# Expert weights fetched per sorted tile, causal masks added by VectorE, and new instruction orders

### Which function is being tuned?

```python
scores = jnp.einsum('bqhd,bkhd->bhqk', q, k) / jnp.sqrt(jnp.float32(D))
scores = jnp.where(causal, scores, jnp.float32(-1e+30))
p = jax.nn.softmax(scores, axis=-1)
...
expert_idx = jnp.argmax(logits, axis=-1)
for e in range(E):                                  # E = 4
    gv = h @ expert_wv[e]                           # 128 -> 2 * 512
    gate_raw, value = jnp.split(gv, 2, axis=-1)
    y = gate_raw * jax.nn.sigmoid(gate_raw) * value @ expert_proj[e]   # 512 -> 128
    out = out + jnp.where((expert_idx == e)[..., None], y, 0.0)
```

### What was edited?

It has three parts. First, the expert weights no longer stay in SBUF: they lie in DRAM as one row of 1536 floats per partition and expert, and SyncE fetches a 786 KB slot for each sorted tile into one of four slots. With the weights as the stationary operand in four pieces, gate and value come out transposed, so that the `turn` step (four transposes and a copy) goes, and TensorE no longer loads the expert indices into registers. Second, the mask matmul of the exps goes; a new VectorE step adds the mask to the diagonal squares in the bank, and ScalarE waits for it. Third, the lists of steps have new orders.

```diff
+                def load_experts(a, b):                        # SyncE
+                    for j in range(a, b):
+                        if j >= SLOTS:
+                            sp.wait_ge(down_psum, count(i, DENSE["down_psum"], j - SLOTS + 1))
+                        elif prv is not None:
+                            sp.wait_ge(down_psum, count(prv, DENSE["down_psum"], SORTED))
+                        if j == 0:
+                            sp.wait_ge(placed, count(i, AHEAD["placed"], 1))
+                        chosen = sp.value_load(expert_i[0:1, j:j + 1], min_val=0, max_val=EXPERTS - 1)
+                        sp.dma_start(wexp[:, j % SLOTS, :], experts[bass.ds(chosen, 1), :, :].rearrange(
+                            "a p f -> p (a f)")).then_inc(slot_loaded[j % SLOTS], 16)
...
                     load_sorted()
+                    load_experts(0, SLOTS)
...
                     shift_rows()
+                if i is not None:
+                    load_experts(SLOTS, SORTED)
...
-                    for j in range(SORTED):                    # TensorE, sort
-                        expert[j] = pe.value_load(expert_i[0:1, j:j + 1], min_val=0, max_val=EXPERTS - 1)
...
-                    mm(ps[:, GATE_BANK[j % 2], :], hsT[:, tile(j)],
-                       wgv[:, bass.ds(expert[j], 1), 0:DFF].rearrange("c a f -> c (a f)"),
-                       start=True, stop=True).then_inc(gate_psum, 1)
+                    for c in range(CHUNKS):
+                        ins = mm(ps[:, GATE_BANK[j % 2], tile(c)], wexp[:, j % SLOTS, tile(c)], hsT[:, tile(j)],
+                                 start=True, stop=True)
+                    ins.then_inc(gate_psum, 1)
...
-                def turn(j):
-                    pe.wait_ge(moe_y, count(i, DENSE["moe_y"], j + 1))
-                    for c in range(CHUNKS):
-                        ins = tr(ps[:, GATE_BANK[j % 2], tile(c)], ym[:, j % 2, tile(c)], idn)
-                    ins.then_inc(yT_psum, 1)
...
                     for h in range(h0, h0 + k):                # TensorE, exps
                         o = (h - h0) * wd
-                        mm(ps[:, b, o:o + wd], kst[0:SHIFT_ROW + PARTS, h, tile(j)],
-                           qst[0:SHIFT_ROW + PARTS, h, j * P:T], start=True, stop=False)
-                        ins = mm(ps[:, b, o:o + P], ident_b[:, :], low_b[:, :], start=False, stop=True)
+                        ins = mm(ps[:, b, o:o + wd], kst[0:SHIFT_ROW + PARTS, h, tile(j)],
+                                 qst[0:SHIFT_ROW + PARTS, h, j * P:T], start=True, stop=True)
                     ins.then_inc(bst_psum, 1)
...
+                def mask(u):                                   # VectorE
+                    j, h, k = EXP_UNITS[u]
+                    wd = T - P * j
+                    dve.wait_ge(bst_psum, count(nxt, AHEAD["bst_psum"], u + 1))
+                    square = ps[:, 5 + u % 2, 0:k * wd].rearrange("p (k w) -> p k w", w=wd)[:, :, 0:P]
+                    v.tensor_tensor(square, square, low_b[:, :].unsqueeze(1).to_broadcast([P, k, P]),
+                                    ALU.add).then_inc(masked, 1)
...
-                    act.wait_ge(bst_psum, count(nxt, AHEAD["bst_psum"], u + 1))
+                    act.wait_ge(masked, count(nxt, AHEAD["masked"], u + 1))
```

More of the change, by code:

```diff
@@ L27 @@
 QBLOCK = 16
+SLOTS = 4
+WROW = 2 * DFF + CHUNKS * C
 FLASH = 64
@@ L110 @@
 )
-PREP_LOADS = 30
+PREP_LOADS = 28
 BLEND_STEPS = 37
@@ L148 @@
[L148 to L152, removed]
@@ L163 @@
[L163 to L167, removed]
@@ L168 @@
[L168 to L177, removed]
@@ L178 @@
-        ("exps", 39), ("transpose_hq", 2), ("exps", 40), ("attend", 3, 0), ("exps", 41), ("exps", 42),
-        ("transpose_hq", 3), ("attend", 3, 1), ("exps", 43), ("down1",), ("attend", 3, 2), ("attend", 3, 3),
+        ("kq", 0), ("kq", 1), ("divide", 0), ("scores", 0, 0), ("scores", 0, 1), ("divide", 1), ("scores", 0,
+        2), ("divide", 2), ("scores", 0, 3), ("divide", 3), ("v", 0), ("join",), ("project_y",), ("kq", 2),
+        ("project_v",), ("scores", 1, 0), ("scores", 1, 1), ("v", 1), ("scores", 1, 2), ("scores", 1, 3),
@@ new lines @@
+        ("z", 0), ("transpose3",), ("kq", 3), ("scores", 2, 0), ("route",), ("v", 2), ("scores", 2, 1),
+        ("rank",), ("scores", 2, 2), ("scores", 2, 3), ("z", 1), ("kq", 4), ("v", 3), ("transpose2",),
+        ("row_max", 0), ("row_max", 1), ("keys1",), ("row_max", 2), ("scores", 3, 0), ("queries1",),
+        ("row_max", 3), ("row_max", 4), ("values1",), ("row_max", 5), ("scores", 3, 1), ("scores1", 0),
+        ("row_max", 6), ("row_max", 7), ("scores1", 1), ("row_max", 8), ("scores1", 2), ("row_max", 9),
@@ new lines @@
+        ("row_max", 10), ("scores1", 3), ("scores1", 4), ("row_max", 11), ("row_max", 12), ("scores1", 5),
+        ("scores1", 6), ("scores1", 7), ("scores", 3, 2), ("row_max", 13), ("z", 2), ("row_max", 14),
+        ("row_max", 15), ("row_max", 16), ("row_max", 17), ("v", 4), ("scores", 3, 3), ("row_max", 18),
+        ("row_max", 19), ("kq", 5), ("row_max", 20), ("scores", 4, 0), ("row_max", 21), ("scores", 4, 1),
+        ("scores", 4, 2), ("row_max", 22), ("z", 3), ("scores", 4, 3), ("row_max", 23), ("kq", 6), ("row_max",
@@ new lines @@
+        24), ("row_max", 25), ("scores", 5, 0), ("v", 5), ("row_max", 26), ("scores", 5, 1), ("row_max", 27),
+        ("row_max", 28), ("probs_T1", 0, 0), ("scores", 5, 2), ("row_max", 29), ("probs_T1", 0, 1), ("z", 4),
+        ("probs_T1", 0, 2), ("row_max", 30), ("row_max", 31), ("scores", 5, 3), ("row_max", 32), ("probs_T1",
+        0, 3), ("row_max", 33), ("kq", 7), ("v", 6), ("scores", 6, 0), ("mix1", 0), ("scores", 6, 1),
+        ("probs_T1", 1, 0), ("row_max", 34), ("row_max", 35), ("scores", 6, 2), ("scores", 6, 3), ("z", 5),
@@ new lines @@
+        ("scores", 7, 0), ("row_max", 36), ("probs_T1", 1, 1), ("row_max", 37), ("v", 7), ("row_max", 38),
+        ("probs_T1", 1, 2), ("scores", 7, 1), ("row_max", 39), ("row_max", 40), ("probs_T1", 1, 3), ("scores",
+        7, 2), ("scores", 7, 3), ("z", 6), ("row_max", 41), ("mix1", 1), ("row_max", 42), ("row_max", 43),
+        ("z", 7), ("project1",), ("sort",), ("shift_rows",), ("ao",), ("exps", 0), ("exps", 1), ("gate", 0),
+        ("value", 0), ("exps", 2), ("exps", 3), ("gate", 1), ("transpose_xq",), ("exps", 4), ("exps", 5),
@@ new lines @@
+        ("value", 1), ("exps", 6), ("transpose1",), ("gate1", 0), ("exps", 7), ("exps", 8), ("down", 0),
+        ("attend", 0, 0), ("attend", 0, 1), ("exps", 9), ("exps", 10), ("up1", 0), ("gate", 2), ("attend", 0,
+        2), ("attend", 0, 3), ("exps", 11), ("exps", 12), ("value", 2), ("project", 0), ("down", 1), ("exps",
+        13), ("exps", 14), ("gate1", 1), ("gate", 3), ("exps", 15), ("exps", 16), ("value", 3), ("down", 2),
+        ("exps", 17), ("exps", 18), ("attend", 1, 0), ("exps", 19), ("exps", 20), ("gate", 4), ("attend", 1,
@@ new lines @@
+        1), ("exps", 21), ("up1", 1), ("value", 4), ("exps", 22), ("attend", 1, 2), ("exps", 23), ("attend",
+        1, 3), ("exps", 24), ("exps", 25), ("down", 3), ("gate", 5), ("transpose_hq", 0), ("exps", 26),
+        ("exps", 27), ("project", 1), ("value", 5), ("gate1", 2), ("down", 4), ("exps", 28), ("up1", 2),
+        ("gate", 6), ("exps", 29), ("attend", 2, 0), ("transpose_hq", 1), ("exps", 30), ("value", 6), ("exps",
+        31), ("gate1", 3), ("attend", 2, 1), ("exps", 32), ("up1", 3), ("down", 5), ("attend", 2, 2), ("exps",
@@ L180 @@
+        33), ("down", 6), ("exps", 34), ("exps", 35), ("attend", 2, 3), ("exps", 36), ("transpose_hq", 2),
+        ("exps", 37), ("turn_x",), ("exps", 38), ("exps", 39), ("transpose_hq", 3), ("exps", 40), ("exps",
+        41), ("attend", 3, 0), ("attend", 3, 1), ("exps", 42), ("exps", 43), ("down1",), ("attend", 3, 2),
+        ("attend", 3, 3),
     ],
     dve=[
-        ("divide", 0), ("divide", 1), ("scores", 0, 0), ("divide", 2), ("scores", 0, 1), ("divide", 3),
-        ("take_over",), ("scores", 0, 2), ("scores", 0, 3), ("project_y",), ("begin",), ("ln3_stats",),
@@ L207 @@
-        ("round_h", 3, 1), ("round_h", 3, 2), ("split", 1), ("down1",),
+        ("place",), ("scores", 2, 2), ("scores", 2, 3), ("ln2_root",), ("ln2_apply",), ("norm", 2),
+        ("row_max", 0), ("row_max", 1), ("row_max", 2), ("row_max", 3), ("scores", 3, 0), ("values1",),
+        ("row_max", 4), ("row_max", 5), ("row_max", 6), ("row_max", 7), ("row_max", 8), ("row_max", 9),
+        ("row_max", 10), ("row_max", 11), ("row_max", 12), ("block_max1", 0), ("block_max1", 1),
+        ("running_max1",), ("scores", 3, 1), ("scores", 3, 2), ("row_max", 13), ("row_max", 14), ("row_max",
@@ new lines @@
+        15), ("row_max", 16), ("shift1", 3), ("row_max", 17), ("sum1", 0), ("sum1", 1), ("sum1", 2), ("sum1",
+        3), ("scores", 3, 3), ("row_max", 18), ("norm", 3), ("row_max", 19), ("scores", 4, 0), ("row_max",
```

(91 more changed lines are left out.)

73 lines of the change are left out of this document (16 added, 57 removed), and 18 rows, old and new, of the table act.

### Where does the old version spend its time?

One profiled execution on the slowest core, in us unless ns is written; L12 is line 12 of the kernel. 1 busy time (PEld: TensorE's weight loads), 2 busy tenths in 40 slices (PEclk: granted clock), 3 DMA queues, 4 the chain that ended last, 5 costly groups with the idle time before them and its releaser, 6 DMA issues.

```text
span 3378.3 us, 51928 instructions
## 1 busy us (share of the span) xinstructions
PE 2893.4 (86%) x17423; PEld 1612.7 (48%) x17423; DVE 2296.7 (68%) x7719; ACT 1738.4 (51%) x4252; POOL 870.8 (26%) x1140
## 2 busy tenths in 40 slices
PE   1589899898989899898989989898988989899854
PEld 1145455454645455463545545454554545454432
DVE  5565777767677777768777676776767677755442
ACT  1255555565555556555555555554555555455521
POOL 0010222323231232323122232312223232222323
PEclk7699899899989989999999999898999999899965
DMA  4130303020020303012030301103030110300000
GB/s 108 23 47 8 49 2 59 2 40 20 15 45 2 58 2 47 13 21 39 2 58 2 47 13 26 34 5 55 2 47 13 26 33 7 50 2 21 1 12 3
DMA packets 112907, 89.32 MB, mean 26 GB/s; under 512 B 11202, under 2 KB 107268, under 8 KB 112644
## 3 DMA queue, kind: packets, MB, share of 16 engines
q1 hardware_dynamic: 93956, 70.25, 13.1%
q0 software_dynamic: 4096, 8.40, 1.1%
q10 hardware_dynamic: 14592, 7.34, 0.8%
HBM read 27.05 MB, written 16.19 MB: 13 GB/s over the span
## 4 chain that ended last, share of the span: by engine, by line
PE 56%; DVE 13%; issue 8%; POOL 8%; DMA 7%; ACT 4%; SPq 4%; POOLq 0%; DVEq 0%; ACTq 0%
PE ps L1589 6%; PE ps L1824 5%; PE ps L1604 5%; PE ps L1659 4%; DMA yg<-y_sorted,place_i 4%; PE ps L1566 4%; DVE ps L1028 4%; PE ps L1723 4%; PE ps L1744 4%; POOL share_s L738 4%; PE ps L1705 3%; PE ps L1626 3%; PE ps L1635 3%; SPq L670 3%; PE ps L1648 3%
## 5 line engine op out<-in xcount | busy, mean ns | idle before, releaser
L1028 DVE CUSTOM_DVE_ANT_0 ps<-ps,causal_b 128x384 f32<-128x384 f32 (+3 forms) x2048 | 949.9, 519 | 256.7 <-PE ps L1705 172.3
L876 ACT ACTIVATE share_a<-ps,nma 128x128 f32<-128x128 f32 (+3 forms) x1024 | 531.9, 527 | 246.9 <-DVE nma L1028 242.3
L944 ACT ACTIVATE share_z<-ps 128x512 f32<-128x512 f32 (+1 forms) x704 | 370.7, 563 | 404.5 <-PE ps L1725 371.3
L721 POOL TENSOR_TENSOR vn<-va,rla 128x512 f32<-128x512 f32 x128 | 133.5, 1043 | 1010.9 <-DVE rla L1183 933.1
L1705 PE MATMUL ps<-kst,qst 96*128 96x128 bf16 (+3 forms) x1024 | 252.0, 329 | 86.0 <-DMA kst<-part 44.1
L1566 PE MATMUL ps<-xnTd,wkqT 128*128 128x512 f32 x512 | 284.3, 683 | 29.7 <-ACT share_a L876 29.7
L1589 PE MATMUL ps<-kq_odd 64*128 64x128 f32 (+3 forms) x1024 | 221.7, 515 | 100.5 <-ACT share_a L876 89.0
L1604 PE MATMUL ps<-share_a,vn 128*64 128x512 f32 (+3 forms) x2048 | 304.5, 439 | 0.4 <-POOL vn L721 0.4
L797 POOL TENSOR_TENSOR share_s<-share_s 128x352 f32<-128x352 f32 (+1 forms) x80 | 80.8, 1010 | 851.4 <-DVE share_s L1088 851.4
L1723 PE MATMUL ps<-qst,kst 99*128 99x512 bf16 (+3 forms) x1024 | 255.3, 304 | 13.0 <-ACT share_z L944 8.9
L1604 PEld LDWEIGHTS ps<-share_a,vn 128*64 128x64 f32 x2048 | 135.8, 137 | 199.4 <-issue 170.6
(11 more groups left out here) (248 smaller groups left out, 5640.6 us busy)
## 6 DMA issues: line engine op xcount, KB each, us to landing
qst<-part SPq DMA_DIRECT2D x144, 128.0 KB
kst<-part SPq DMA_DIRECT2D x144, 128.0 KB
share_r<-h_sorted SPq DMA_DIRECT2D x16, 448.0 KB, 3.5
y_sorted<-share_a ACTq DMA_DIRECT2D x16, 448.0 KB, 3.0
xin<-in_L_attn_x SPq DMA_DIRECT2D x16, 256.0 KB, 3.9
xk<-xn SPq DMA_DIRECT2D x16, 256.0 KB, 15.5
xres<-in_L_attn_x SPq DMA_DIRECT2D x16, 256.0 KB, 13.0
out<-xn SPq DMA_DIRECT2D x16, 256.0 KB, 16.1
```

The costliest lines, as they stand in the source:

```text
L876: activation(pa[:, h % 4, OFF[t]:OFF[t] + P * (t + 1)], ps[:, b + k, 0:P * (t + 1)], ACT.Exp, bias=nma[:, h, t:t + 1], scale=-1.0, accum_o ...
L944: activation(pt[:, n % 2, h % 4:h % 4 + k, 0:wd], src, ACT.Exp, scale=SCALE_B)\
L1028: return v.tensor_tensor_reduce(out=at, in0=at, in1=causal_b[:, T - P * (t + 1):T], scale=-1.0, scalar=3e38, op0=ALU.add, op1=ALU.min, acc ...
```

### How fast was the old version?

| what | value |
|---|---|
| median of 3 runs | 3374.2 us (3372.18 to 3394.67) |
| the profiled execution, and its span | 3380.11 us, 3378.3 us |
| busy, share of span | TensorE 86%, VectorE 68%, ScalarE 51%, GpSimd 26% |
| moved by DMA over the span | 89.32 MB, mean 26 GB/s |
| from one L1659 to that of the next pass, by the chain of waits | 1050.12 to 1244.60 us |
| a gate of 512 columns (L1626, 2 records), by the chain | 0.91 us |
| four matmuls of 128 columns (L1579, 8 records), by the chain | 0.89 us |
| VectorE busy in 1047-1067, 1067-1087, 1087-1107, 1107-1117 us | 14.89, 13.73, 14.06, 6.14 us |

### What was predicted before the run?

TensorE was taken to bound the stage of gates and exps, with VectorE the limit after the change. Of 10 us relief per pass, 4 to 5 remain: 16 x 4.3 = 69 us, giving 3305 us, range 3210 to 3400 us.

### Faster or slower?

Faster: a run takes 2.7% less time than it did.

The changed kernel takes 3290.48 us (median of 4 runs, 3280.86 to 3296.24) where the kernel before takes 3376.31 us in the same comparison: a ratio of 0.9733, 95% interval 0.969 to 0.9775. The profiled executions have spans of 3288.1 and 3378.3 us.

The account below looks back on a forecast made before the run.

Parts of the forecast that it names:

- a relief of 10 us per pass: Stage of gates and exps: TensorE loses mask matmuls, turns and register loads, together about 10 us; 4 to 5 should remain.
- The register loads, 2.8 us per pass: Behind the sort, ahead of L1711: seven register loads hold TensorE for 2.8 us per pass, which the change removes.
- Masks and turns, 7 to 8 us per pass off TensorE: Gates and exps: 64 mask matmuls cost about 4 us, seven turns 3 to 4 us; TensorE loses both.
- The price of a mask matmul: Exps on TensorE: each lasts 0.22 us, but the next score matmul starts 0.06 us after; 64 cost about 4 us.
- VectorE's 15.4 us of masks: Exps: 44 mask additions bring VectorE from 48.8 to 64 us, so the stage's limit changes from TensorE to VectorE.
- The rival, masks queuing behind VectorE's longer steps: Exps: each pass becomes 4 us longer, about 3440 us; chance of slower by over 1% 0.19.
- The gates in four pieces cost nothing: Expert gates: the chain of waits has 0.91 us for one of 512 columns, 0.89 us for four of 128.
- The fetches: Expert weights: about 5.5 MB per pass, mostly where DMA engines are idle; 3 MB less at the start saves a few microseconds.

### Why the prediction held in its total and missed in its parts

The kernel became faster mainly because TensorE no longer loads seven expert indices into registers ahead of the transposed maxima. With those loads alone taken out (each tile takes a fixed expert, so the expert part computes with other weights at the same shapes), the kernel before went from 3373.5 to 3315.2 us (58 us); with the new lists for the dense scores half as well, to 3276.4 us (97 us). The whole change came to 3290.5 us, 86 us below the kernel before. The move of the masks to VectorE, by itself, costs: with the masks given back to TensorE the changed kernel takes 3246.1 us, 44 us less.

The prediction was 3305 us in a range of 3210 to 3400 us, from a relief of 10 us per pass, of which 4 to 5 should remain. A pass became 5.6 us shorter in the mean. Point by point:

- **The register loads, 2.8 us per pass: right, but too small.** They held TensorE for 2.77 us, and the output projection behind them then ran at a granted clock of 0.80, in 8.60 us; without the rest it has 1.00 and takes about 7.3 us. With the loads alone taken out a pass lost 3.8 us and not 2.8. The two levels of the clock are 1.2 and 2.4 GHz, so a mean of 0.80 is part of the stretch at the lower one. The Trainium skill ("TensorE: Matmul & The Clock Gate", What's actually happening) says that the clock follows how busy TensorE has recently been and is low after idle time. The 0.80 behind the gap and the 1.00 without it agree.
- **Masks and turns, 7 to 8 us per pass off TensorE: the relief is real, its worth was wrong.** This is the step that failed. A part of that relief was expected to remain, and the stage of the exps stayed at 56.0 us in the mean (55.9 before). TensorE's record there fell from 54.88 busy of 55.80 us to 52.59 of 57.00. With the masks back on TensorE the same stage takes 53.9 us, so what else the change did to that half (turns, fetches, gates, lists) is worth some 2 us, and moving the masks took it away. About half of that goes with the clock: in the seven passes at a granted clock of 1.00 the changed kernel's exps take 55.0 us, in the six at 0.94 they take 57.3 us, while with the masks on TensorE the clock there is 1.00 in all of them.
- **The price of a mask matmul: right.** It shows 0.22 us in its record, and the next score matmul starts 0.06 us after it (59 ns in the median of the whole trace). The busy time of all of them, 195.8 us, suggested a gain three times that large. The Trainium skill ("Perfetto Trace Analysis", Identifying the Most-Contended Engine) says that the busy share of matmuls is no good measure of the distance to the roofline, because pipelined instructions look smaller in a trace. These rows agree that the busy time misleads, but the other way round: records of 0.22 us stand 0.06 us apart.
- **VectorE's 15.4 us of masks: right as a sum of records (15.0 us measured), incomplete in kind.** It was taken as a new limit by work. That is part of it: VectorE has 47.49 busy of 57.00 us, and its waits come to about 5 us, nearly all for scores to mask. But two things delay the exps. With TensorE's masks kept, short steps of 165 ns in the same chain made the stage 56.5 us and the kernel 3288.4 us; full steps beside the chain, on data that nobody waits for, made it 57.3 us and 3290.1 us; without either it is 53.9 us and 3246.1 us. Neither run is pure: the short steps still have some 6 us of work per pass, and the full ones ran on SBUF and were 1.7 us longer per pass. No run gave the exps more than two PSUM banks, so whether more would hide the chain is not shown.
- **The rival, masks queuing behind VectorE's longer steps: it happened, and was outweighed.** In the first pass four steps of 0.7 us ahead of two masks stopped TensorE for 3.48 us, and the exps there took 52.5 us instead of 36.7 us. That pass lost 14.2 us by the masks' move.
- **The gates in four pieces cost nothing: right.** 0.90 us each, against 0.91 us.
- **The fetches: right.** TensorE waits for none of the 112. With 3 MB less to load, its first transposes start at 20.44 us and not at 28.38 us; every kernel with resident weights starts them at 28 us.
- **The new lists: missing from the sum.** Alone on the kernel before, those of the scores half gave 20 us (ratio 0.9939, 0.9915 to 0.9963). The stretch from the first scores1 to the maxima lost 2.2 us by them, 2.9 us without the register loads, and 5.7 us with both edits; the 2.2 us come from an execution 13 us below its median. How the lists do it was not taken apart; a part may be the clock, which is 0.95 in that stretch with the new lists (1153.8 to 1232.6 us) and 0.92 before (1163.0 to 1244.3 us).

So the total came out near by luck, because the misses cancelled: nothing came from the exps half in the steady passes, more than counted from the register loads, and an uncounted part from the lists. What stays open is the share of the turns, the fetches and the exps half's own lists in the 30 us between 3276.4 and 3246.1 us; they were not taken apart.

### What carries over to other kernels?

Work that moves from a full engine to one with slack also moves into that engine's list and into the chain: before counting the relief, look at how many buffers the chain has, and at what stands ahead of the new step in the list. Idle time of TensorE that is put down to "issue" is worth looking into first: register loads show in no busy row, and they cost the gap and the slower matmuls behind it. When a change has several parts, measure them one by one; here the best version kept two of three. And compare a stage in passes of the same granted clock: here the same exps took 55.0 us at 1.00 and 57.3 us at 0.94.

### What was not expected?

- In six of the last 13 passes of the changed kernel the exps have a granted clock of 0.94, with 6.8 us at the lower level, and are 2.3 us longer than in the seven at 1.00. TensorE rests about 4 us in these exps, in passes of either kind; before, and with the masks back on TensorE, it rests about 1 us, and the clock is 1.00 in all 13. The scores half from the first scores1 to the maxima shows it too: it is 75.4 to 75.6 us in seven passes, and 77.0 to 78.5 us in six with more time at the lower level. Why the clock falls in some passes and not in others stays open.
- The masks' chain alone lost 42 us and their work alone 44 us, both beside TensorE's masks; together, without TensorE's masks, they lost 44 us. An estimate for the exps at a clock of 1.00 has the two add: 53.9 us, less 3.8 us of mask matmuls, plus 2.6 us for the chain and 2.4 us for the work, gives 55.1 us, and those seven passes take 55.0 us. They work in different places: in the exps of one pass TensorE rested 3.4 us for banks in the changed kernel, and 0.5 us where only the work was there.
- The new lists of the scores half brought a wait of their own. VectorE's second-layer norm reuses the tile that the store of the output still reads. Its row in the kernel before, then in the changed one:

```profile
L1068 DVE TENSOR_SCALAR xn<-xp,mv,ry 128x128 f32<-128x128 f32 x64 | 17.9, 343 | 7.0 <-DMA out<-xn 6.6
```

```profile
L1079 DVE TENSOR_SCALAR xn<-xp,mv,ry 128x128 f32<-128x128 f32 x64 | 17.8, 342 | 34.2 <-DMA out<-xn 33.9
```

  In the kernel before with those lists alone the idle time is 27.7 us, so most of it comes with the lists and not with the fetches.
